# A recommender's top network: the tail of the last tile is put in another order, and half of a transpose becomes a copy

### Which function is being tuned?

```python
e = jnp.stack([tbl_0[ids[:, 0]], ..., tbl_25[ids[:, 25]]], axis=1)
sd = jnp.einsum('bfd,bd->bf', e, r_dense_features)
ss = jnp.einsum('bfd,bgd->bfg', e, e)
iu, ju = jnp.triu_indices(26, k=1)
pairs = ss[:, iu, ju]
z = jnp.concatenate([r_dense_features, sd, pairs], axis=1)
h = jnp.concatenate([z, r_dense_features], axis=1)      # 607 columns
h = jnp.maximum(h @ W_top1 + b_top1, 0.0)               # 512
h = jnp.maximum(h @ W_top2 + b_top2, 0.0)               # 256
y = h @ W_top3                                          # 1
```

### What does the change do?

For the last tile alone, `turn_gram` transposes 27 columns from PSUM and copies the 13 wrapped columns from the transposed ones in SBUF, in place of transposing them from PSUM too. On TensorE, layer 2 of tile 14 is cut into its two halves, and the turn of tile 15's features stands between them. Layer 3 of tile 14, which stood ahead of layer 1 of tile 15, now follows it. Layers 2 and 3 of tile 15 write to another PSUM buffer, and their wait for the copied results of tile 14 goes. ScalarE's instructions are put in the same order.

```diff
@@ -185,6 +185,8 @@
         h1_whole = [psH1[:, m, :] for m in range(M1)]
         h1_halves = [psT[1][:, m, :] for m in range(M1 // 2)] + [psT[2][:, m, :] for m in range(M1 // 2, M1)]
         psF_last = psT[0]
+        psH2_last = psT[0]
+        psY_last = psT[0][0:1, KT, :]
 
         consts_loaded = sem("consts_loaded")
         w1d_loaded = sem("w1d_loaded")
@@ -472,20 +474,20 @@
                     nc.scalar.activation(h1[:, m, :], where[m], ACT.Relu,
                                          bias=b1s[:, m:m + 1]).then_inc(h1_ready, 1)
 
-            def hidden2(pair, q):
+            def hidden2(pair, q, where=psH2):
                 act.wait_ge(l2_done, 2 * pair + (q + 1))
 
                 act.wait_ge(l3_done, 2 * pair + q)
                 for m in range(M2):
-                    nc.scalar.activation(h2[:, m, :], psH2[:, m, :], ACT.Relu,
+                    nc.scalar.activation(h2[:, m, :], where[:, m, :], ACT.Relu,
                                          bias=b2s[:, m:m + 1]).then_inc(h2_ready, 1)
 
-            def results(pair, q):
+            def results(pair, q, where=psY):
                 act.wait_ge(l3_done, 2 * pair + (q + 1))
                 if q == 1 or not is_pair(pair, 0):
 
                     act.wait_ge(y_stored, 32 * pair + 16 * q)
-                nc.scalar.copy(y_sb[:, :], psY).then_inc(y_copied, 1)
+                nc.scalar.copy(y_sb[:, :], where).then_inc(y_copied, 1)
                 act.wait_ge(y_copied, 2 * pair + (q + 1))
                 act.dma_start(out[:, bass.ds((2 * pair + q) * P, P)], y_sb[:, :]).then_inc(y_stored, 16)
 
@@ -549,12 +551,12 @@
             take_features(final, 0)
             fill(final, 1, LAST_STAGES[3], False, False)
             hidden1(final, 0)
+            take_features(final, 1, psF_last)
             hidden2(final, 0)
-            take_features(final, 1, psF_last)
+            hidden1(final, 1, h1_halves)
             results(final, 0)
-            hidden1(final, 1, h1_halves)
-            hidden2(final, 1)
-            results(final, 1)
+            hidden2(final, 1, psH2_last)
+            results(final, 1, psY_last)
 
             act.wait_ge(y_stored, 16 * TILES)
 
@@ -590,11 +592,16 @@
                 dve.wait_ge(gram_done, 2 * pair + (q + 1))
 
                 dve.wait_ge(packed_ready, 2 * pair + q)
-                for lo, n in ((0, NV), (NV, SHIFTS)):
+                last = is_pair(pair, PAIRS_OF_TILES - 1) and q == 1
+                for lo, n in ((0, NV),) if last else ((0, NV), (NV, SHIFTS)):
                     src = psG[:, :, 0:PER_BANK * NV].rearrange("p k (g j) -> p j k g", j=NV)[:, 0:n, :, :]
                     dst = gram[:, :, lo:lo + n].rearrange("p i j -> p j i")
                     nc.vector.transpose(dst, src).then_inc(gram_turned, 1)
 
+                if last:
+
+                    dve.wait_ge(gram_turned, 4 * pair + 3)
+                    nc.vector.tensor_copy(gram[:, 0:NV, NV:WIDE], gram[:, 0:NV, 0:SHIFTS]).then_inc(gram_turned, 1)
                 dve.wait_ge(gram_turned, 4 * pair + (2 * q + 2))
 
                 dve.wait_ge(feat_turned, 2 * pair + q)
@@ -770,23 +777,24 @@
                 if done is not None:
                     last.then_inc(done, 1)
 
-            def layer2(pair, q):
-
-
-                for m in range(M2):
+            def layer2(pair, q, ms=range(M2), where=psH2):
+
+
+                for m in ms:
                     for k in range(M1):
                         if m == 0:
 
                             pe.wait_ge(h1_ready, (2 * M1) * pair + (M1 * q + (k + 1)))
-                        last = nc.tensor.matmul(psH2[:, m, :], w2s[:, k, m * P:(m + 1) * P], h1[:, k, :],
+                        last = nc.tensor.matmul(where[:, m, :], w2s[:, k, m * P:(m + 1) * P], h1[:, k, :],
                                                 start=(k == 0), stop=(k == M1 - 1))
-                last.then_inc(l2_done, 1)
-
-            def layer3(pair, q):
+                if ms[-1] == M2 - 1:
+                    last.then_inc(l2_done, 1)
+
+            def layer3(pair, q, where=psY):
 
                 pe.wait_ge(h2_ready, (2 * M2) * pair + (M2 * q + M2))
                 for k in range(M2):
-                    last = nc.tensor.matmul(psY, w3s[:, k:k + 1], h2[:, k, :],
+                    last = nc.tensor.matmul(where, w3s[:, k:k + 1], h2[:, k, :],
                                             start=(k == 0), stop=(k == M2 - 1))
                 last.then_inc(l3_done, 1)
 
@@ -859,15 +867,14 @@
             products(final, 1, 1)
             layer1(final, 0, range(2, M1))
             layer1_dense(final, 1, h1_halves)
-            layer2(final, 0)
+            layer2(final, 0, range(0, 1))
             turn_features(final, 1, psF_last)
-            layer3(final, 0)
+            layer2(final, 0, range(1, M2))
             layer1(final, 1, range(0, M1 // 2), h1_halves, l1_half_done)
             layer1(final, 1, range(M1 // 2, M1), h1_halves)
-
-            pe.wait_ge(y_copied, TILES - 1)
-            layer2(final, 1)
-            layer3(final, 1)
+            layer3(final, 0)
+            layer2(final, 1, range(M2), psH2_last)
+            layer3(final, 1, psY_last)
 
 
 def kernel(**inputs):
```

### What did one profiled run look like?

The page is one execution under the profiler, slowest core; times in us unless marked ns, Lnnn a source line. Parts: engine busy times, 40 slices in busy tenths (PEclk is TensorE's granted clock), DMA queues, the critical chain, the costliest instruction groups (busy, mean ns, idle before and its releaser), DMA issues.

```text
span 370.7 us, 14819 instructions
## 1 busy us (share of the span) xinstructions
PE 342.7 (92%) x6458; PEld 319.8 (86%) x6458; DVE 229.9 (62%) x133; ACT 153.4 (41%) x393; POOL 263.6 (71%) x286
## 2 busy tenths in 40 slices
PE   1877997899999999999999999999999999999986
PEld 1766897789998899989998899988999889988885
DVE  5696999197934699076870968527892569503330
ACT  1688272236323453155422454233532444324713
POOL 6777777777777777777777777777777777777500
PEclk9999999999999999999999999999999999999999
DMA  6993478222322323223232222222222222222100
GB/s 172 268 218 86 121 201 248 53 80 73 73 74 61 78 65 77 65 57 77 74 74 58 68 74 71 78 57 72 68 73 64 57 56 57 54 52 53 52 5 0
DMA packets 23718, 31.17 MB, mean 84 GB/s; under 512 B 6722, under 2 KB 17746, under 8 KB 23692
## 3 DMA queue, kind: packets, MB, share of 16 engines
q0 software_dynamic: 8896, 18.24, 19.3%
q1 hardware_dynamic: 14764, 12.55, 13.1%
q10 hardware_dynamic: 32, 0.01, 0.0%
HBM read 30.77 MB, written 0.01 MB: 83 GB/s over the span
## 4 chain that ended last, share of the span: by engine, by line
PE 82%; DVE 11%; issue 5%; DMA 1%; ACT 1%; SPq 0%; DVEq 0%
PE psT L673 33%; PE psG L735 13%; PE psM L768 12%; PE psT L697 8%; PE psM L781 8%; DVE hot L570 8%; PE psM L759 3%; PE psM L789 2%; DVE low L585 2%; PE psM L748 1%; DMA ids_here<-picks 1%; PE psT L768 1%; DVE gram L596 0%; ACT high L385 0%; ACT psM L384 0%
## 5 line engine op out<-in xcount | busy, mean ns | idle before, releaser
L348 POOL DMA_INDIRECT rows<-tbl,idx x272 | 257.0, 945 | 83.6 <-issue 80.8
L570 DVE TENSOR_TENSOR hot<-ids_here,psR 125x2048 fp32r<-125x2048 int16 (+1 forms) x69 | 166.6, 2445 | 13.3 <-PE psT L673 8.7
L596 DVE STREAM_TRANSPOSE gram<-psG 128x864 f32<-128x864 f32 (+1 forms) x32 | 43.3, 1434 | 112.1 <-PE psG L735 112.0
L673 PE MATMUL psT<-hot,high 125*128 125x256 f32 x586 | 85.5, 289 | 7.8 <-DVE low L585 5.9
L673 PEld LDWEIGHTS psT<-hot,high 125*128 125x128 f32 x586 | 74.4, 189 | 11.1 <-issue 5.1
L673 PE MATMUL psT<-hot,low 125*128 125x256 f32 x586 | 81.4, 282 | 0.0
L673 PEld LDWEIGHTS psT<-hot,low 125*128 125x128 f32 x586 | 74.9, 188 | 0.0
L418 ACT COPY emb<-psT 128x128 f32<-128x128 f32 x69 | 28.0, 406 | 95.2 <-PE psT L673 86.5
L735 PE MATMUL psG<-emb 128*27 128x27 f32 x4096 | 53.6, 193 | 6.5 <-issue 2.2
L735 PEld LDWEIGHTS psG<-emb 128*27 128x27 f32 x4096 | 44.2, 104 | 16.4 <-issue 10.6
L428 ACT COPY emb<-psT 128x512 f32<-128x512 f32 (+1 forms) x80 | 43.5, 556 | 17.0 <-PE psT L697 17.0
(11 more groups left out here) (41 smaller groups left out, 132.6 us busy)
## 6 DMA issues: line engine op xcount, KB each, us to landing
ids_here<-picks SPq DMA_DIRECT2D x69, 64.0 KB
rows<-tbl,idx POOLq DMA_INDIRECT x272, 2.6
raw<-tbl SPq DMA_DIRECT2D x6, 448.0 KB
raw<-tbl SPq DMA_DIRECT2D x3, 560.0 KB
rows<-dense SPq DMA_DIRECT2D x16, 64.0 KB
w1p<-w_pairs SPq DMA_DIRECT2D x1, 702.0 KB
gram<-w_dense SPq DMA_DIRECT2D x1, 512.0 KB, 8.2
w2s<-w SPq DMA_DIRECT2D x1, 512.0 KB, 6.0
```

What stands on the lines that cost most here:

```text
L348: pool.indirect_dma_start(out=rows[q][:, s, :], out_offset=None, in_=tables[f], in_offset=bass.IndirectOffsetOnAxis(ap=idx[:, tile, f:f + ...
L570: nc.vector.tensor_tensor(hot[k % HOTS][:, 0:ch, :], ids_here[k][0:KR, :].unsqueeze(1).broadcast_to([KR, ch, 2 * P]), psR[0:KR, row_at[ch] ...
L596: nc.vector.transpose(dst, src).then_inc(gram_turned, 1)
L673: last = nc.tensor.matmul(bank[:, 0:2, :], part, one, start=(m == 0), stop=(m == len(parts) - 1))
```

### How fast was the old version?

| What | Before |
|---|---|
| Median of three runs | 374.69 us |
| Profiled execution, its own time | 372.48 us |
| Its span in the trace | 370.7 us |
| TensorE matmuls busy (PE) | 342.7 us, 92% |
| VectorE busy (DVE) | 229.9 us, 62% |
| ScalarE busy (ACT) | 153.4 us, 41% |
| GpSimd busy (POOL) | 263.6 us, 71% |
| Share of TensorE in the chain that ended last | 82% |

### Did it help?

Change in run time: -0.39%.

Over 20 runs each, the median went from 373.54 us to 372.41 us. The ratio is 0.9961, with a 95% interval of 0.9945 to 0.9976: a small gain, clear of noise, and larger than forecast. The profiled execution took 372.45 us, with a span of 370.6 us, beside 372.48 and 370.7 us before, so the two spans show nothing of the gain. The stretch ahead of the tail hides it: the last Gram product ended at 356.80 us in the trace before and at 357.54 us in the trace after.

What follows compares the result with a forecast made beforehand. One serial chain after the last Gram product sets the end, bound by TensorE except for hand-overs to ScalarE. Layer 1 0.9 us earlier, less 0.25 us for layer 3, takes 0.65 us off 374.69: 374.0 us, between 373.1 and 375.0.

Steps and rivals of the forecast that it cites:

- The starting point: Whole kernel: time before the change, 374.69 us, from which the forecast gain was taken.
- The spread of the runs before: Whole kernel: earlier runs lay between 373.35 and 375.02 us; the expected gain was less than this spread.
- the range: Whole kernel: time expected between 373.1 and 375.0 us.
- The turn 0.9 us earlier: Tail, TensorE: tile 15's turn, behind eight instead of sixteen layer 2 matmuls, could start near 360.1 us instead of 361.11.
- Layer 1 0.9 us earlier: Tail: layer 1 of tile 15 starts about 0.9 us earlier, near 361.6 us, as layer 2's second half drains.
- ran in the hole before layer 1, where it cost nothing: Tail before the change: layer 3 of tile 14, 0.60 us, was free ahead of layer 1 of tile 15.
- 0.25 us given back: Tail: layer 3 of tile 14, now between layers 1 and 2 of tile 15, costs 0.25 of its 0.60 us.
- the sum for the tail: Tail: 0.9 us gained less 0.25 us given back, 0.65 us off, 0.17%.
- The copy of the wrapped columns: Tail, VectorE: copy takes 0.52 us instead of 0.98 as a transpose, so packing ends near 359.8 us.
- The way to slower: Tail: late packed products leave the turn no gain, layer 3 adds its whole 0.60 us: 375.3 us.

Runs made afterwards that it cites:

- the repeat: Whole change and order alone rerun on one chip, 12 runs each, beside 23 of the kernel before: 373.34 us, ratio 0.9976; 374.26 us, ratio 0.9984.

### Why was the prediction wrong?

**What made the kernel faster.** The main cause is the new order of the tail: TensorE no longer stops for the activations of tile 14 between layer 2 and layer 3. That stop put 0.70 us on the chain of waits that ends with the last store; the turn of tile 15's features, 0.33 us, which had run inside the stop, is on it in exchange, and smaller gains in layers 1, 2 and 3 add 0.39 us. From the last Gram product to the last store the kernel took 12.39 us before and 11.62 us after, and with the new order alone, all 40 columns still transposed from PSUM, 11.63 and 11.64 us in two traces. The new order includes the other PSUM buffer for layers 2 and 3 of tile 15, which was not run by itself. It does not give the gain alone: with only the turn moved, or only layer 3, the kernel had it too, and the tail was 12.72 and 12.46 us. Within the new order it may be worth 0.36 us, by an estimate: layer 2 of tile 15 began at 365.48 us in the trace after, and the results of tile 14, for which it would else have waited, were copied by 365.58 + 0.26 = 365.84.

**The starting point failed.** The prediction took 0.65 us off 374.69 us, the median of three runs. Over 20 runs the median of the same kernel was 373.54 us, 1.15 us lower, and 373.74 and 374.22 us in two later comparisons. From 373.54, the same 0.65 us would have given 372.89 us; measured were 372.41. Of the 0.48 us between them the tail explains 0.12, and the rest stays open. The spread of the runs before, which the prediction itself set against the gain, was wider than the gain, and the range should have allowed for that on the low side.

**The turn 0.9 us earlier: right.** The turn's matmuls started 4.31 us after the last Gram product before and 3.41 after. The prediction put half of layer 2's 2.20 us at about 1.0, where half is 1.10; eight of these matmuls took 0.89 us on the chain. TensorE ran the turn behind what stood ahead of it: with the copy alone, packing had ended 1.35 us before the turn's first weight load. The Trainium skill, "TensorE: Matmul & The Clock Gate", in "Step-by-step: what each phase is for", says that matmuls stay in program order and only weight loads are pulled ahead. The traces agree for the matmuls: with the copy alone those of the turn began 1.46 us after packing had ended, behind all sixteen of layer 2.

**Layer 1 0.9 us earlier: too small.** It started 5.71 − 4.53 = 1.18 us earlier. The error is in the step that layer 3 of tile 14 "ran in the hole before layer 1, where it cost nothing". The chain of waits before went through exactly that layer 3 and its activations; the prediction took layer 3's 0.60 us from this chain without drawing this from it. With layer 3 moved behind layer 1 and the turn left where it was, layer 1 started 5.37 us after the last Gram product instead of 5.71. Of these 0.34 us, 0.18 are ScalarE's: it copied the features at 4.84 us instead of 5.02, no longer behind the activations. The rest came between the copy and layer 1, where layer 3 was still on TensorE. In the whole change the start of layer 1 gained 1.18 − 0.90 = 0.28 us beyond the turn's: 0.18 between the turn and the copy, 0.10 between the copy and layer 1.

**0.25 us given back: too small as well.** The prediction held that layer 3, moved between layers 1 and 2 of tile 15, would cost 0.25 of its 0.60 us, the rest hidden in layer 2's wait for its activations. From the first weight load of layer 1 to the last store it was 369.19 − 362.51 = 6.68 us before and 369.16 − 362.07 = 7.09 us after: 0.41 us. Layer 3 is on the chain with 0.53 us, and layer 2 behind it became only 0.11 us shorter, 2.11 to 2.00. The wait that was to hide it was 0.01 us on the chain before. That layer 1 gained more and layer 3 cost more than forecast are errors that lean opposite ways, and it is by luck that the sum for the tail, 0.65 us against 0.77 measured, came out near.

**The copy of the wrapped columns: needless.** The prediction held that packing must not end later than the start of the turn, near 360.1 us, and had 360.08 us as its end before. These two numbers already said that the old transpose was just in time. The copy itself, put at 0.52 us, took 0.35. The copy alone left the tail at 12.39 us and the time at a ratio of 0.9997; its removal from the whole change lengthened the tail by 0.01 to 0.02 us.

**The way to slower** was that the turn gains nothing because packing comes late, and layer 3 adds its 0.60 us. Packing did not come late. With the turn left behind all of layer 2 that is the kernel with layer 3 moved alone: its tail was 12.46 us, 0.07 us longer than before, since moving layer 3 starts layer 1 sooner by itself.

**What stays open.** The tail's 0.77 us is 0.77 / 373.54 = 0.21% of the time, a ratio of 0.9979. The first comparison's interval, 0.9945 to 0.9976 with 20 runs each, ends just under it; that of a repeat with 12 runs against 23, 0.9954 to 0.9999, holds it, and so do those of the new order alone, 0.9961 to 0.9998 and, in the repeat, 0.9959 to 1.0009. In eight traces of six kernels the last Gram product ended anywhere from 356.80 to 359.82 us, 3.0 us apart. The granted clock of TensorE may be one reason: in the tail (356 to 370 us) it was at its full level, 2.4 GHz (1.00), in all eight traces, but between 20 and 60 us its mean was 1.00 of that in the trace before, 0.96 after and 0.91 in the repeat of the whole change. It is not the only one: with the turn moved alone it was 1.00 there too, and the last Gram product ended at 358.57 us. Whether the change also shortens that stretch by a few tenths, or the runs of the first comparison merely fell so, these runs do not settle. No trace shows a mechanism for such a shortening.

### What carries over to other kernels?

On a serial tail, follow the chain of waits through every hand-over before you call an instruction free: what stands in a "hole" may be what makes the hole. Two moves can each be worth nothing and be worth something together: the turn alone made the tail 0.33 us longer and layer 3 alone 0.07 us longer, and both together 0.76 us shorter, because each left one of two waits for ScalarE in place, 0.70 us for the activations or 0.55 us for the copy of the features. Where the gain is smaller than the run-to-run spread, measure the changed stretch in each trace from an anchor just ahead of it, and take the level of the kernel before from many runs.

### What did the runs show of the hardware?

- The tail, from the last Gram product to the last store, repeats far better than the launch: 11.62 us in both traces of the whole change, while the profiled executions took 372.45 and 373.75 us.
- Two copies of VectorE with 351 elements per partition, both from SBUF to SBUF, differ: 0.348 us for the wrapped columns (27 rows of 13 to 27 rows of 13) and 0.52 us for the packing, which reads along a diagonal and writes one dense run. The Trainium skill, "VectorE: DVE Perf Modes", in "What auto-detection actually checks", says that a copy within SBUF uses the two-port mode when the outermost dimensions of both operands are even or equal. The first copy, at 27 and 27, agrees; if the dense run counts as one dimension of 351, against 27 on the other side, it fails the rule, which would explain the second; that is not shown, as no run here changed its shape.
- TensorE's pause between the 21st and the next Gram product of the last stretch, which the profile puts to issue, was 0.94 us in the traces before and after, and between 0.93 and 1.52 us in the others. It lies ahead of the end of the last Gram product and is part of what moves the launch.
